# Cross-attention and an RWKV block on eight cores: pair rates on TensorE, gate and decay matmuls interleaved, second bonus on GpSimd, output of the second half in two banks of 64 tokens

### Which function is being tuned?

```python
# cross-attention over channels (8 x 256 x 512), then one RWKV block; E=512, H=32 heads of 16
x = attention(x, ctx) + x
xa = ln(x); sx = shifted(xa) - xa
xxx = tanh((xa + sx*maa_x) @ maa_w1)            # five hidden groups of 32
xk, xw, xv, xr, xg = (xa + sx*(maa_stack[j] + xxx[j] @ maa_w2[j]) for j in range(5))
w = exp(-exp(time_decay + tanh(xw @ td_w1) @ td_w2))
r, k, v, g = xr @ Wr.T, xk @ Wk.T, xv @ Wv.T, silu(xg @ Wg.T)
def step(s, rkvw):                              # over the 256 tokens
    a = k_t[..., :, None] * v_t[..., None, :]
    out = einsum('bhi,bhij->bhj', r_t, u*a + s)
    return a + w_t[..., :, None]*s, out
og = groupnorm(out) * gn_w + gn_b
x1 = x + (og*g) @ Wo.T
xc = ln(x1); sx2 = shifted(xc) - xc
xk2, xr2 = xc + sx2*ffn_k, xc + sx2*ffn_r
return x1 + sigmoid(xr2 @ Wfr.T) * (square(relu(xk2 @ Wfk.T)) @ Wfv.T)
```

### Which lines change?

- TensorE adds the rates of the two tokens of a pair in a bank and ScalarE takes exp(-sum) from it; VectorE multiplied the two decays before.
- The gate's hidden part of the second half is made in the bank of the decay's. The gate's mixing matmuls are issued in turn with the decay's, on rows 64 to 96 and 0 to 63; a row of ones carries the gate's `maa_stack`. The gate is mixed in two VectorE operations in place of five.
- The two bonus products of the second half run on GpSimd, from a copy that ScalarE makes of the bank. The first-token parts go from GpSimd to ScalarE, the input of the second half's first matmul from ScalarE and GpSimd to VectorE, and the second half's first layer norm is applied on ScalarE.
- GpSimd still makes 14 chunks, but in two buffers, each chunk's product ahead of the add of the one before.
- The output of the second half goes to two banks of 64 tokens each. The last chunk's product, the sums, squares, variance and root are done by these parts.
- For the first half the norm's weight and bias are applied on ScalarE, and the gate after them; the second bonus sum on TensorE is put ahead of the first half's variance.
- The bias matmuls into the output bank are gone. TensorE issues half of `back_fr(0)` ahead of the last sums and half behind the variance.

```diff
+            def pair_rates(h):
+                pe.wait_ge(rate_ready, (h + 1) * SL)
+                of = rate[:, 1 - h:SL, :]
+                ps = claim(h, "pairs")[:, 0:(SL - 1 + h) * HT].rearrange("p (s m) -> p s m", m=HT)
+                mm(ps, ident, firsts(of), start=True, stop=False)
+                mm(ps, ident, seconds(of), start=False, stop=True).then_inc(front_filled, 1)
...
+            def decay_and_gate(h):
                 pe.wait_ge(tw_ready, h + 1)
+                pe.wait_ge(hb_ready, 1)
+                use, slots_of = ("td2s", range(1, SL)) if h == 0 else ("td2", range(SL))
+                ps, of_gate = slots(claim(h, use)), slots(claim(h, "m4"))
+                for s in range(SL):
+                    if s in slots_of:
+                        decay = mm(ps[:, s, :], td_w2[:, s, :], tw[:, toks(h)], start=True, stop=True)
...
+                    last = mm(of_gate[:, s, :], maa_w2b[:, s, :], h_b[:, toks(h)], start=True, stop=True)
...
+            def reduce_part(q, s, g):
+                rows = states[:, buf(1, s * G // GP + g // GP), (g % GP) * SL:(g % GP + 1) * SL, part(q)]
+                return mm(part_slots(q)[H * g:H * (g + 1), :, :], red, rows, start=(s == 0), stop=(s == SL - 1))
+            def wkv_reduce_second(s):
...
+                for gp in range(G // GP):
+                    pe.wait_ge(prod_ready, NCH + s * (G // GP) + gp + 1)
+                    for q in range(2):
+                        for g in range(gp * GP, (gp + 1) * GP):
+                            last = reduce_part(q, s, g)
...
             wkv_bonus(0)
             td_hidden(1)
-            wkv_reduce(0, 0)
-            td_out(1)
+            wkv_reduce_first(0)
+            decay_and_gate(1)
+            project(1, "r", "Wr", MIX_R)
+            wkv_reduce_first(1)
             wkv_bonus_out(0)
+            pair_rates(1)
             project(0, "g", "Wg", MIX_G)
-            wkv_reduce(0, 1)
-            project(1, "r", "Wr", MIX_R)
-            mix(1, MIX_G)
-            wkv_reduce(0, 2)
-            wkv_reduce(0, 3)
+            wkv_reduce_first(2)
+            wkv_reduce_first(3)
+            wkv_bonus(1)
+            head_variance()
             back_residual(0)
-            project(1, "g", "Wg", MIX_G, range(0, 1), last_part=False)
-            head_variance(0)
-            project(1, "g", "Wg", MIX_G, range(1, SL))
+            project(1, "g", "Wg", MIX_G)
             back_wo(0)
-            wkv_bonus(1)
-            wkv_reduce(1, 0)
-            wkv_bonus_out(1)
+            wkv_reduce_second(0)
             back_xcT(0)
             back_shift(0)
-            wkv_reduce(1, 1)
+            wkv_reduce_second(1)
+            wkv_bonus_out(1)
             back_fk(range(0, SL))
-            wkv_reduce(1, 2)
-            back_fr(0)
-            wkv_reduce(1, 3)
+            wkv_reduce_second(2)
             back_residual(1)
-            head_variance(1)
-            back_bias(1, range(0, 1))
+            back_fr(0, range(0, PAIR))
+            wkv_reduce_last()
+            wkv_reduce_end(0)
+            wkv_reduce_end(1)
+            part_variance(0)
+            part_variance(1)
+            back_fr(0, range(PAIR, SL))
             back_wo(1)
...
+            def last_prod():
...
+                for q in range(2):
...
+                    v.tensor_tensor(out, st, r_row, ALU.mult).then_inc(last_prod_ready, 1)
...
+            def back_scale_first():
+                dve.wait_ge(gstd_ready, 1)
+                v.reciprocal(rstd[:, toks(0)], rstd[:, toks(0)]).then_inc(grstd_ready, 1)
...
+                v.tensor_tensor(yw[:, :, toks(0)], slots(reduce_bank), r_row, ALU.mult).then_inc(scaled, 1)
+            def back_gate():
+                dve.wait_ge(gate_ready, 1)
+                dve.wait_ge(affine_ready, SL)
+                v.tensor_tensor(yw[:, :, toks(0)], slots(reduce_bank), gate[:, :, toks(0)], ALU.mult).then_inc(normed, SL)
...
+            def second_bonus_values():          # GpSimd
...
+                row = bonus_row[:, 0:T].unsqueeze(1).to_broadcast([P, SL, T])
+                g_.tensor_tensor(bonus_v[:, :, toks(1)], v_sb[:, :, toks(1)], row, ALU.mult).then_inc(bonus_v_ready, 1)
+                row = bonus_row[:, T:T + HT].unsqueeze(1).to_broadcast([P, SL, HT])
+                g_.tensor_tensor(bonus_v2[:, :, :], firsts(v_sb[:, :, toks(1)]), row, ALU.mult).then_inc(bonus_v_ready, 1)
...
             keys(0)
-            for c in range(2, NCH):
+            products(0, 2)
+            products(0, 3)
+            add(0, 2)
+            for c in range(4, NCH):
                 products(0, c)
-                add(0, c)
+                add(0, c - 1)
             keys(1)
-            for c in range(0, 6):
+            products(1, 0)
+            add(0, NCH - 1)
+            row0(0)
+            for c in range(1, 6):
                 products(1, c)
-                if c % 2 == 0:
-                    row0(c)
-                add(1, c)
-            ln_power(0, ln2_var, ln2_rstd, lvar2_ready, lrstd2_ready)
+                add(1, c - 1)
+                if c % 2 == 1:
+                    row0(c + 1)
+                if c == 4:
+                    second_bonus_values()
```

More of the change, by code:

```diff
@@ L171, in halves, with part, part_slots, part_toks @@
             return x.rearrange("p s (m e) -> p s m e", e=2)
+        def part(q):
+            return slice(q * HT, (q + 1) * HT)
+        def part_slots(q):
+            return part_bank[q][:, 0:SL * HT].rearrange("p (s t) -> p s t", t=HT)
+        def part_toks(q):
+            return slice(T + q * HT, T + (q + 1) * HT)
         def firsts(x):
@@ L418, in front_w1_first, with front_w1 @@
                 last.then_inc(front_filled, 1)
-            def front_w1_gate():
-                ps = claim(0, "w1b")
+            def front_w1(h):
+                ps = claim(h, "w1")
                 for s in range(SL):
[L423 to L433, removed]
+                    pe.wait_ge(xx1_ready, s + 1)
+                    last = mm(ps[:, 0:T], maa_w1[:, s, 0:P], xx1[:, s, :], start=(s == 0), stop=(s == SL - 1))
                 last.then_inc(front_filled, 1)
             def mix(h, *group):
[L438 to L443, removed]
+                pe.wait_ge(ha_ready, h + 1)
                 ps = [slots(claim(h, f"m{f}")) for f in group]
@@ L469, in first_values, with project @@
                             last.then_inc(front_filled, 1)
-            def project(h, use, name, f, outs=range(SL), last_part=True):
+            def project(h, use, name, f, outs=range(SL)):
                 pe.wait_ge(w_landed[name], 16)
@@ L494, in td_hidden, with gate_hidden, first_gate_hidden, first_decay @@
                     last = mm(ps[0:DD, 0:T], td_w1[:, s, :], xm[MIX_W][:, s, :], start=(s == 0), stop=(s == SL - 1))
+                if h > 0:
+                    last = gate_hidden(ps, xx1)
                 last.then_inc(front_filled, 1)
-            def td_out(h, use="td2", slots_of=range(SL)):
-                pe.wait_ge(tw_ready, h + 1)
-                ps = slots(claim(h, use))
-                for s in slots_of:
-                    last = mm(ps[:, s, :], td_w2[:, s, :], tw[:, toks(h)], start=True, stop=True)
+            def gate_hidden(ps, mixing_input):
+                for s in range(SL):
+                    last = mm(ps[DD:DD + DM, 0:T], maa_w1[:, s, P:NMIX * DM], mixing_input[:, s, :], start=(s == 0), stop=(s == SL - 1))
+                return last
+            def first_gate_hidden():
+                gate_hidden(claim(0, "w1b"), xx).then_inc(front_filled, 1)
+            def pair_rates(h):
[4 more added lines that the diff above has]
+                mm(ps, ident, seconds(of), start=False, stop=True).then_inc(front_filled, 1)
+            def first_decay():
+                pe.wait_ge(tw_ready, 1)
+                ps = slots(claim(0, "td2"))
+                mm(ps[:, 0, :], td_w2[:, 0, :], tw[:, toks(0)], start=True, stop=True).then_inc(front_filled, 1)
+            def decay_and_gate(h):
+                pe.wait_ge(tw_ready, h + 1)
+                pe.wait_ge(hb_ready, 1)
+                use, slots_of = ("td2s", range(1, SL)) if h == 0 else ("td2", range(SL))
+                ps, of_gate = slots(claim(h, use)), slots(claim(h, "m4"))
+                for s in range(SL):
+                    if s in slots_of:
+                        decay = mm(ps[:, s, :], td_w2[:, s, :], tw[:, toks(h)], start=True, stop=True)
+                        if s == SL - 1:
+                            decay.then_inc(front_filled, 1)
+                    last = mm(of_gate[:, s, :], maa_w2b[:, s, :], h_b[:, toks(h)], start=True, stop=True)
                 last.then_inc(front_filled, 1)
@@ L529, in wkv_bonus_out, with wkv_reduce_last, wkv_reduce_end @@
+            def wkv_reduce_last():
+                pe.wait_ge(prod_ready, NH * NCH - 1)
+                for q in range(2):
+                    for g in range(GP):
+                        reduce_part(q, SL - 1, g)
+            def wkv_reduce_end(q):
```

(144 more changed lines are left out.)

280 lines of the change are left out of this document (143 added, 137 removed), and 6 rows, old and new, of the table FRONT_BANKS.

### Where does the old version spend its time?

The page is one execution under the profiler, slowest core; times in us unless marked ns, Lnnn a source line. Parts: engine busy times, 40 slices in busy tenths (PEclk is TensorE's granted clock), DMA queues, the critical chain, the costliest instruction groups (busy, mean ns, idle before and its releaser), DMA issues. The chain is left out here.

```text
span 136.7 us, 2321 instructions; the slowest of 8 cores (134.7 to 136.7 us)
## 1 busy us (share of the span) xinstructions
PE 122.1 (89%) x830; PEld 88.3 (65%) x830; DVE 98.9 (72%) x198; ACT 56.7 (41%) x141; POOL 64.6 (47%) x60
## 2 busy tenths in 40 slices
PE   6779899799999999999999999496879988999960
PEld 6726695579666899999597849252575344487540
DVE  1013899789979719999999999989899745567040
ACT  4021925440549760024522982927435252144200
POOL 0000739121003899999989999999494000100000
PEclk9999999999999999999999999999999999999997
DMA  2999999999810000025520000000000000000101
GB/s 28 240 255 307 291 381 327 344 369 321 316 41 2 0 5 0 0 46 107 104 54 0 2 0 5 2 0 0 0 5 0 0 0 0 0 0 35 41 16 66
DMA packets 6027, 12.69 MB, mean 93 GB/s; under 512 B 928, under 2 KB 4000, under 8 KB 4992
## 3 DMA queue, kind: packets, MB, share of 16 engines
q1 hardware_dynamic: 6016, 12.54, 30.3%
HBM read 10.97 MB, written 0.52 MB: 84 GB/s over the span
## 5 line engine op out<-in xcount | busy, mean ns | idle before, releaser
L1372 POOL TENSOR_TENSOR products_now<-vrep,ctx_in 128x1024 f32<-128x1024 f32 x14 | 33.1, 2362 | 1.9 <-POOL pairs L1379 1.7
L898 DVE TENSOR_TENSOR_SCAN pairs<-bank,pairs 128x260 f32<-128x260 f32 x32 | 20.2, 679 | 0.1
L911 DVE TENSOR_TENSOR states<-pairs,bank 128x2048 f32<-128x2048 f32 (+1 forms) x9 | 18.4, 2047 | 0.7 <-DVE pairs L898 0.4
L1379 POOL TENSOR_TENSOR pairs<-products_now 128x512 f32<-128x512 f32 x14 | 14.5, 1039 | 1.4
L801 DVE SCALAR_TENSOR_TENSOR bank<-bank,consts,sx 128x128 f32<-128x128 f32 x36 | 10.1, 348 | 2.9 <-PE bank L451 2.9
L564 PE MATMUL bank<-Wo,exp_T 128*128 128x512 f32 x16 | 7.4, 605 | 2.8 <-DVE exp_T L930 1.9
L1415 POOL TENSOR_SCALAR vrep<-vrep,sum_inv 128x512 f32<-128x512 f32 x4 | 2.7, 693 | 14.2 <-DVE sum_inv L750 14.2
L526 PE MATMUL bank<-states,heads 128*32 128x512 f32 x64 | 8.6, 604 | 0.1
L477 PEld LDWEIGHTS bank<-xm,Wk 128*128 128x128 f32 x64 | 7.4, 192 | 1.1 <-issue 0.8
L477 PE MATMUL bank<-xm,Wk 128*128 128x128 f32 x64 | 7.9, 280 | 0.0
L477 PEld LDWEIGHTS bank<-xm,Wr 128*128 128x128 f32 x64 | 7.3, 192 | 1.0 <-issue 0.8
(11 more groups left out here) (174 smaller groups left out, 252.8 us busy)
## 6 DMA issues: line engine op xcount, KB each, us to landing
Wv<-in_Wv SPq DMA_DIRECT2D x1, 1024.0 KB, 9.9
Wk<-in_Wk SPq DMA_DIRECT2D x1, 1024.0 KB, 12.2
Wr<-in_Wr SPq DMA_DIRECT2D x1, 1024.0 KB, 14.0
Wg<-in_Wg SPq DMA_DIRECT2D x1, 1024.0 KB, 16.5
Wo<-in_Wo SPq DMA_DIRECT2D x1, 1024.0 KB, 19.3
Wfk<-in_Wfk SPq DMA_DIRECT2D x1, 1024.0 KB, 21.4
Wfr<-in_Wfr SPq DMA_DIRECT2D x1, 1024.0 KB, 25.0
Wfv<-in_Wfv SPq DMA_DIRECT2D x1, 1024.0 KB, 26.7
```

The costliest lines, as they stand in the source:

```text
L898: v.tensor_tensor_scan(st, w, st, 0.0, ALU.mult, ALU.add).then_inc(scanned, 1)
L911: v.tensor_tensor(out, st, r_row, ALU.mult).then_inc(prod_ready, n)
L1372: g_.tensor_tensor(*kv_operands(h, c), ALU.mult).then_inc(pool_kv_ready, 1)
L1379: g_.tensor_tensor(*add_operands(h, c), ALU.add).then_inc(pool_added, 1)
```

### What were the times without the change?

| | |
|---|---|
| median of 3 runs | 140.07 us |
| profiled execution's own time | 138.49 us |
| its span on the slowest core | 136.7 us (other cores 134.7 to 136.4) |
| TensorE matmul busy | 122.1 us, 89% |
| VectorE busy | 98.9 us, 72% |
| GpSimd busy | 64.6 us, 47% |
| ScalarE busy | 56.7 us, 41% |

### Faster or slower?

Change in run time: +1.6%.

The changed kernel took 141.55 us (median of 5 runs, 141.04 to 142.55) beside 139.50 us for the kernel before (5 runs, 138.51 to 140.54): ratio 1.016, 95% interval 1.010 to 1.022. So it is 1.6% slower, with an interval that lies wholly above 1 and has 2% in it, where 137.6 us was forecast.

What follows compares the result with a forecast made beforehand. It took TensorE (full about 35 to 86 us) and VectorE (51 to 108 us) as the bound. About 1.7 us, plus 0.8 us from small gaps and a faster feed-forward way, off 140.07 us gave 137.6 us, range 134.8 to 140.6.

Steps and rivals of the forecast that it cites:

- 137.6 us: Whole kernel: forecast time, from 140.07 us; chances 0.43 faster, 0.44 within 2%, 0.13 slower.
- The first output projection starts at about the same time: TensorE, first half's output projection: starts near 87.5 us, hardly earlier, despite VectorE's saved work ahead of it.
- The pair rates cost TensorE 1.9 us: TensorE up to the first output projection: four added matmuls of 192 or 256 columns, about 1.9 us.
- Decay and gate matmuls overlap and give 1.9 us back: TensorE: decay and gate, 1.13 and 1.15 us, overlap on different rows; about 1.9 us back over both halves.
- The forecast's way to slower: TensorE: no decay and gate overlap, costlier split sums, first projection near 89.3 us; 141.5 us; chance of slower 0.13.
- split sums that cost 0.4 us a slot: TensorE, part of the slower case: the split sums cost it 0.4 us a slot.
- The last product ends 1.0 us earlier: VectorE behind the first projection: loses the bonus products, about 1.0 us; last product ends near 107.4, not 108.4 us.
- the way from it to the second projection is 4.1 us in place of 4.8: Last product to second output projection: sums, squares and root in halves, less queued on TensorE; 4.1 us, was 4.8.
- GpSimd runs some 6 us ahead of the scans at the end: GpSimd at the end: some 6 us ahead of the scans, so its doubled buffers were given nothing.
- A faster way to the feed-forward part and small gaps bring 0.8 us more: First output to its feed-forward part, and small gaps closed on VectorE: may bring 0.8 us more.
- most of VectorE's gain turns into a wait: VectorE ahead of the first projection: most of its gain becomes waiting, as the projection starts hardly earlier.
- the 1.46 us bonus sum: TensorE ahead of the first projection: the moved bonus sum costs 1.46 us, where 1.87 us stood idle.

### Why was the prediction wrong?

The main cause: the change turned TensorE's waits around the first half's output projection (1.87 us ahead of it, 1.05 and 1.26 us behind it) into one pause of 2.17 us, with one of at most 0.8 us to follow, behind 57 us of dense work (no wait over 0.6 us), and after it the granted clock of TensorE fell. It stood at half for up to some 7 us on part of the cores and at 0.81 for the last 35 us on four to six of them in most executions, so that the slowest core needed 139.3 us in the profiled execution where a core of the same execution at full clock needed 132.8. With eight idle matmuls in that pause the kernel took 136.8 us in place of 141.9 on the same chip, with every core at 0.987 or more. With that order of TensorE alone put into the kernel before, it took 1.015 times as long (1.006 to 1.024), the loss of the whole change.

The kernel before had paid for its pauses as well: with all three filled it took 138.0 us in place of 140.7. So, as an estimate from these differences, the change added some 2.5 us of lost clock (5.1 against 2.7) and took about 0.9 us out of the schedule, which is near the 2.05 us that it lost in the measurement.

The length of that one pause is not the whole condition. With the bonus sum put back behind the projection the longest pause was 0.91 us, the half clock was nearly gone, and four to six cores still had means of 0.943 to 0.956: 141.0 us.

Point by point, where nothing else is said on cores at a clock of 1.000. The projections and the last matmuls of the kernel before on such a core, core 7:

```profile
86.42 3.70 PE L564 MATMUL bank<-Wo,exp_T 128*128 128x512 f32 x8 [1.87 <-DVE exp_T L930]
...
111.88 3.70 PE L564 MATMUL bank<-Wo,exp_T 128*128 128x512 f32 x8 [0.92 <-DVE exp_T L934]
...
127.20 3.62 PE L623 MATMUL bank<-Wfv,exp_sum 128*128 128x352 f32 x16
```

- *The first output projection starts at about the same time, 87.5 against 87.8 us.* Right, on cores of equal clock: 86.45 us against 86.42. VectorE's saved work ahead of it did turn into a wait: in its layer norm it stood 1.53 us for the projection, where it had stood 0.40 us.
- *The pair rates cost TensorE 1.9 us.* Right for the matmuls: they took 0.77 us in the first half and 1.06 us in the second. Not counted was that TensorE then stood 0.56 us in the second half for ScalarE's exponential of these sums.
- *Decay and gate matmuls overlap and give 1.9 us back.* Right: in the second half the sixteen instructions ran in turn from 64.8 to 65.95 us, 1.2 us for what took 1.13 and 1.15 us apart, and in the first half they took 1.1 us in place of 0.9 and about 1.1. The forecast's way to slower, that they would not overlap, did not happen. Nor did its other part, split sums that cost 0.4 us a slot: a slot took 1.08 us for 1.06. The 141.5 us that it gave for this case is near the measured time by luck.
- *The last product ends 1.0 us earlier, the way from it to the second projection is 4.1 us in place of 4.8.* Too large: the product ended at 106.67 against 107.05 us, 0.4 us, and the way was 4.43 against 4.83, again 0.4. VectorE had lost the bonus products (1.0 us) but stood 0.36 us for ScalarE's root in the layer norm and 0.57 us more between the next scan and its product. The sum of 0.8 us is what the second projection shows (111.10 against 111.88), where 1.7 were counted.
- *GpSimd runs some 6 us ahead of the scans at the end.* Misread: it was 6.4 us ahead of the last scan but one, and its last add ended at 103.06 us, 2.8 us ahead of the scan at 105.86 (core 5 of the kernel before). Nothing in the sum hung on it.
- *A faster way to the feed-forward part and small gaps bring 0.8 us more.* No: nothing beyond the 0.9 us showed at full clock.
- *137.6 us.* Two terms were too large, 1.7 us that measured 0.8 and 0.8 us that measured next to nothing; they would have left the kernel faster by the rest. The step that failed, and turned the sign, is that waits on TensorE were counted by their length alone: a pause of TensorE was taken as free time ("most of VectorE's gain turns into a wait"), and the 1.46 us bonus sum as filling idle time at no cost. The runs showed that the order of work around such a pause decides the clock of what follows. The forecast had no term for that, neither in the sum nor in its way to slower. The pause was worth 5.1 us in the changed kernel, some six times the schedule's gain, and about 2.5 us of that were new. The profile had a hint, the clock of core 0 of the kernel before from 88 to 92 us, just behind its 1.9 us pause (third figure from the end):

```profile
88.00:90.00 2.00, 2.00 (x4) 0.83 (x3) 2.00 (x3) 1.02 (x4) 1.83 (x2) 0.54 0.00 0
90.00:92.00 2.00, 2.00 (x4) 0.85 (x3) 0.35 (x1) 0.00 (x0) 1.83 (x2) 0.61 0.00 0
```

Cores 2 and 3 had the same, and the means of 0.987 of all three stood in the list of cores.

What stays open is how the 0.81 is brought about. It came with one pause of 2.2 to 2.5 us and with several of 0.5 to 0.9 us. It came seldom with the three pauses of the kernel before. With eight idle matmuls ahead of the projection and the pause of 2.18 us left, five of six executions had cores at 0.930 to 0.955 and one had none. In the 8 executions in which the pauses had been filled it never came. For the executions without a trace these counts take a low mean clock of a core for the 0.81.

### What carries over to other kernels?

Before an order of TensorE is changed in a kernel that keeps it dense on all cores, list its pauses and the clock of every core behind them; a move that joins short waits into a longer one can cost more than all the work that it saves, as it did here. Idle matmuls into a free bank, sized to the wait, are a cheap test and here also a cure: 2% off the kernel before, 3.6% off the changed one. Shortening the one long wait to several under 1 us was no cure here. Compare two schedules on cores of equal granted clock first, and only then the times of the slowest core.

### What did the hardware show that was not expected?

- A granted clock of 0.81, between the two levels, held from about 104 us to the end; at it, the 512-column matmuls of an output projection took 4.38 us where they took 3.67 at 1.00. It began between 104 and 106 us on every core that had it, in four traces, with or without a stretch at half clock ahead of it. In one execution cores 4 and 5 alone had a mean that low (0.944 and 0.941).
- It came after a pause of TensorE, and did not in the same kernel when that pause was filled with more matmuls, though 57 us of dense work on eight cores had gone ahead of it in both.
- A pause of 2.17 us at a clock of 1.00 was followed on some cores by 3 to 7 us at half clock, and on others of the same execution by none.
- Matmuls on rows 0 to 63 and 64 to 96, issued in turn into two banks, ran at the time of one set: 1.2 us in place of 1.13 and 1.15 us one behind the other.
